# Head attention's prologue in a two-layer attention and mixture-of-experts kernel: where the query rotation runs, and in what steps the first maxima are taken

## Chip, cores and metric

One Trainium2 chip, all 8 cores, no communication between them: each core computes 128 of the 1024 rows of the output. The metric is the device time in microseconds (us) of the slowest core. All times below are of this case's runs and of one profiled execution.

## What is computed

Two layers on x (4 x 256 x 256); every sublayer is added to its input, after a layer norm without weights:

```python
x = x + layer0_attention(norm(x), ctx)          # one head, softmax over 256
x = x + layer0_ffn(norm(x), ...)                # 8 experts, top 2, silu, and a shared expert
x = x + layer1_attention(norm(x), ctx, pos, pos, Wq, Wkv, Wout, bout)
x = x + layer1_ffn(norm(x), ...)                # 8 experts, top 2, gelu, and a shared expert

# layer 1 attention: 32 heads of 8 dimensions
q, (k, v) = x @ Wq, split(ctx @ Wkv)
q, k = rope(q, pos), rope(k, pos)               # x1*cos - x2*sin, x1*sin + x2*cos
w = softmax(q @ k.T / sqrt(8))
x_out = (w @ v) @ Wout + bout
```

## The kernel before

Each core holds its 128 rows (the partitions) and goes through the four sublayers once. Every engine has one hand-written list of instructions, and semaphores order the engines against each other; nothing is scheduled by a program. The change lies in **head attention** (layer 1's attention) and in what runs beside its start.

**The norm in front of it.** VectorE adds the FFN's result (`xb`, L1130), subtracts the mean (`xn_q`, L1136), waits for ScalarE's sum of squares and computes the inverse root `rstd_q` by a guess from the bits (L991, L992) and three Newton pairs (L1141, L1142). The queries' products are made from `xn_q` without the root, so they run beside this chain (L588): three pieces, for groups 0 and 1, groups 2 and 3, and groups 4 to 7. A **group** is four heads; there are G = 8 groups.

**Rotation** (`rotate`, from L282): two products with cosine and sine, then a difference and a sum, then the result is split into a half-precision high part, the same again, and a low part (the rest), which lie in slots of 32 columns for each head (`qa`; for keys `ka`). VectorE rotates query pieces 0 and 1 from PSUM, with the root applied in the two products (L289); ScalarE scales piece 2 into `q_s` (L890) and GpSimd rotates it, and before that both batches of keys. A tile named `turned`, `turn_cos` or `turn_sin` belongs to the rotation.

**Maxima and logits.** The rotated queries are transposed (`queries_turn`, L598) and copied by ScalarE (`take_queries`, L895). For each group, `natural` (L616) makes the 4 x 256 scores with queries on the partitions, VectorE takes their negated maxima straight from PSUM into the slot column `MAXROW` of `qa` (L1167), the group is transposed again with that column (`max_turn`, L626, copied by ScalarE, L899), and `logits` (L638) makes scores minus maximum with the keys on the partitions. ScalarE takes the exponentials (`weights`, L905), and `values` (L654) multiplies them with the values. The keys' operand `kz` is filled by 12 DMAs on SyncE's queue (L349) in three parts, from `kaT`.

TensorE's order is: products of queries, `stirred(2, 4)`, `queries_turn(0)`, a stir, `natural(0)`, `natural(1)`, `queries_turn(1)`, three stirs, `max_turn(0)`, `queries_turn(2)`, `natural(2)`, then for each g: `logits(2g)`, `max_turn(g+1)`, `logits(2g+1)`, `values(g-1)`, `natural(g+3)`. A **stir** (`stirred`, L440) is a product of constants that nobody reads; it keeps TensorE busy.

**Beside it, GpSimd** splits the last FFN's weights into high and low half-precision parts: eight instructions of 128x1280, four `w_h` (an addition of zero, L400) and four `w_l` (a subtraction, L405). The first `w_h` starts as soon as `xn_q` is ready; the rotation of piece 2 and the sum `xb_bout` (L420) come after it, then the other seven. The FFN at the end waits for them (`w1_low`, `w2_low`).

Behind attention, the last norm has a root of its own (L1182, L991, L992, L1187), and the FFN ends the kernel.

## Time and profile before

| | us |
|---|---|
| median of 3 runs (range) | 79.73 (79.59 to 80.00) |
| profiled execution, its own time | 78.95 |
| its span, slowest core (core 5) | 77.2 |
| spans of the 8 cores | 75.2 to 77.2 |
| busy on core 5: TensorE, VectorE, ScalarE, GpSimd | 65.3, 53.3, 43.1, 52.6 |

The span runs from a core's first to its last instruction; 78.95 - 77.2 = 1.75 us of the execution's time lie around it. PE is TensorE, PEld its weight load, DVE VectorE, ACT ScalarE, POOL GpSimd, SP SyncE. L1141 is line 1141 of the kernel. A busy time contains waiting inside an instruction. Tiles named `hid_h` and `hid_l` in the attention stage are the weights' and results' tiles, which reuse the FFN's memory. Columns of a row are explained at its group.

### The profile page before, as it was taken

What the parts mean: (1) busy time and instruction counts of PE and PEld (TensorE: products, weight loads), DVE (VectorE), ACT (ScalarE), POOL (GpSimd) and SP (SyncE); (2) the same over time, 40 slices, a digit from 0 to 9 for tenths busy, and PEclk for the clock granted to TensorE, in tenths of its full rate; (3) what the DMA queues carried; (4) which work ended last, traced back from release to release, by engine and by line L of the source; (5) the groups of instructions that cost most, each with busy time, mean ns of one, the idle gap of its engine ahead of it and who ended that gap; (6) DMA issues with size and microseconds to landing.
All of it is one profiled execution on the core that took longest, in us unless ns stands there. A gap on an engine that the chain in (4) does not pass through costs nothing.

```text
span 77.2 us, 1601 instructions; the slowest of 8 cores (75.2 to 77.2 us)
## 1 busy us (share of the span) xinstructions
PE 65.3 (85%) x548; PEld 42.6 (55%) x548; DVE 53.3 (69%) x175; ACT 43.1 (56%) x106; POOL 52.6 (68%) x65
## 2 busy tenths in 40 slices
PE   3994796699999999997907798999999887999850
PEld 1263251358668689885602374666675434896540
DVE  3577989988898564037899959576924268869820
ACT  3318785599796324228411149687875481596400
POOL 7619169999949999917469999999999200044800
PEclk9999999999999999999999569999999999999998
DMA  0979999999999998953223200000000000000001
GB/s 19 274 167 296 322 285 324 324 301 330 336 283 253 258 268 277 300 179 119 81 56 97 55 0 8 0 0 0 8 0 0 0 0 0 8 0 4 0 0 68
DMA packets 5706, 10.23 MB, mean 133 GB/s; under 512 B 601, under 2 KB 4290, under 8 KB 5698
## 3 DMA queue, kind: packets, MB, share of 16 engines
q1 hardware_dynamic: 5554, 10.09, 44.5%
q8 instruction: 4, 0.07, 0.3%
q10 hardware_dynamic: 144, 0.04, 0.2%
q14 instruction: 4, 0.03, 0.1%
HBM read 9.47 MB, written 0.13 MB: 124 GB/s over the span
## 4 chain that ended last, share of the span: by engine, by line
PE 52%; DVE 26%; ACT 8%; issue 5%; DMA 4%; POOL 1%; DVEq 0%
PE bank L513 12%; PE bank L541 8%; PE bank L654 6%; PE bank L638 5%; DMA tok_s<-in_tok 4%; PE bank L616 4%; DVE newton_q L1141 3%; PE bank L666 2%; PE bank L528 2%; PE bank L440 2%; PE bank L676 2%; ACT hid_h L905 1%; ACT hid_h L937 1%; DVE xn_b L1098 1%; DVE qa L299 1%
## 5 line engine op out<-in xcount | busy, mean ns | idle before, releaser
L440 PE MATMUL bank<-stir 128*128 128x512 f16 x36 | 11.7, 442 | 1.3 <-POOL stir L365 1.3
L1167 DVE TENSOR_REDUCE qa<-bank 128x4 f16<-128x1024 f32 x8 | 9.6, 1227 | 2.9 <-PE bank L616 2.9
L905 ACT ACTIVATE hid_h<-bank 128x512 f32<-128x512 f32 x16 | 9.6, 606 | 2.8 <-PE bank L638 2.8
L400 POOL TENSOR_TENSOR w_h<-w_s,zero 128x1280 f16<-128x1280 f32 x4 | 9.3, 2315 | 2.0 <-DVE xn_q L1136 2.0
L405 POOL TENSOR_TENSOR w_l<-w_s,w_h 128x1280 f16<-128x1280 f32 x4 | 10.5, 2614 | 0.2
L386 POOL TENSOR_TENSOR hid_l<-hid_s,hid_h 128x768 f16<-128x768 f32 (+1 forms) x6 | 9.2, 1556 | 1.3 <-ACT hid_h L793 1.3
L431 POOL TENSOR_TENSOR hid_l<-hid_l 128x128 f16<-128x128 f32 (+1 forms) x6 | 3.3, 561 | 9.8 <-ACT hid_l L944 8.1
L541 PE MATMUL bank<-down_s,act0T 128*128 128x256 f32 (+1 forms) x28 | 6.7, 379 | 0.0
L440 PEld LDWEIGHTS bank<-stir 128*128 128x128 f16 x36 | 3.7, 109 | 4.4 <-issue 1.4
L638 PEld LDWEIGHTS bank<-qmT,kz 128*128 128x128 f16 x64 | 4.5, 100 | 2.9 <-issue 1.0
L793 ACT CAST hid_h<-hid_s 128x768 f16<-128x768 f32 (+1 forms) x8 | 6.0, 778 | 0.0
L638 PE MATMUL bank<-qmT,kz 128*128 128x128 f16 x64 | 5.6, 221 | 0.4
L616 PE MATMUL bank<-kz,qT 128*128 128x512 f16 x16 | 5.1, 414 | 0.2 <-ACT qT L895 0.2
L541 PEld LDWEIGHTS bank<-down_s,act0T 128*128 128x128 f32 (+1 forms) x28 | 5.0, 190 | 0.5
L654 PE MATMUL bank<-hid_h,va 128*32 128x128 f32 x128 | 5.2, 279 | 0.0
L381 POOL TENSOR_TENSOR hid_l<-hid_s,hid_h 128x384 f16<-128x384 f32 x4 | 3.6, 915 | 2.2 <-ACT hid_h L801 2.2
L843 ACT ACTIVATE half<-bank,half_factor 128x384 f32<-128x384 f32 (+1 forms) x5 | 2.8, 561 | 3.8 <-PE bank L513 3.7
L513 PE MATMUL bank<-hid_h,xnT_h_b 128*128 128x384 f16 (+1 forms) x20 | 4.6, 312 | 0.1
L513 PE MATMUL bank<-hid_h,xnT_l_b 128*128 128x384 f16 (+1 forms) x20 | 4.7, 314 | 0.0
L513 PE MATMUL bank<-hid_l,xnT_h_b 128*128 128x384 f16 (+1 forms) x20 | 4.6, 312 | 0.0
L1020 DVE SCALAR_TENSOR_TENSOR both<-half,bank 128x384 f32<-128x384 f32 (+1 forms) x5 | 2.6, 519 | 2.6 <-ACT half L843 2.6
L275 PE MATMUL bank<-xnT_h_c,w_h 128*128 128x128 f16 x20 | 3.6, 219 | 0.4 <-DVE xnT_l_c L1008 0.4
(237 smaller groups left out, 165.7 us busy)
## 6 DMA issues: line engine op xcount, KB each, us to landing
hid_s<-in_hid SPq DMA_DIRECT2D x4, 768.0 KB, 10.4
w_s<-in_w SPq DMA_DIRECT2D x2, 1280.0 KB, 16.3
down_s<-in_down SPq DMA_DIRECT2D x1, 896.0 KB, 17.0
down_s<-in_down SPq DMA_DIRECT2D x1, 768.0 KB, 16.4
att_s<-in_att SPq DMA_DIRECT2D x1, 517.0 KB, 13.2
hid_s<-in_hid SPq DMA_DIRECT2D x1, 448.0 KB, 14.1
ctx_s<-in_ctx SPq DMA_DIRECT2D x1, 257.0 KB, 3.1
att_s<-in_att SPq DMA_DIRECT2D x1, 256.0 KB, 11.6
```

The costliest lines, as they stand in the source:

```text
L386: g.tensor_tensor(hid0_l[:, part], hid0_s[:, part], hid0_h[:, part], ALU.subtract).then_inc(hid0_low[s], 1)
L400: g.tensor_tensor(high, src, zero[:].to_broadcast(list(src.shape)), ALU.add).then_inc(w_high, 1)
L405: g.tensor_tensor(rest_of, src, high, ALU.subtract).then_inc(low, 1)
L440: mm(bank[:, k, 0:512], stir[:, 0:P], stir[:], start=True, stop=True)
L513: last = mm(place, rows["b"][:, c * P:(c + 1) * P], part, start=(kind == 0 and c == 0), stop=(kind == len(kinds) - 1 and c == DC - 1))
L541: last = mm(Y0, act0T[0:m, c], down0_s[0:m, c], start=(c == 0), stop=(c == NC0 - 1))
L616: last = mm(natural_place(g)[:, 2 * k:2 * k + 2], qT1[:, g], kz[:, 2 * k:2 * k + 2, g], start=True, stop=True)
L638: last = mm(logits_place(i)[:, j, t], kz[:, 2 * k + j, g, t * P:(t + 1) * P], qmT[:, g], start=True, stop=True)
L654: last = mm(place[r, at:at + P], va[:, t, HG * g + j], wT[:, (2 * g + j // 2) % WRING, j % 2, t], start=(t == 0), stop=(t == KT - 1))
L793: copy(hid0_h[:, piece0(s, k)], hid0_s[:, piece0(s, k)]).then_inc(hid0_high[s], 1)
L905: act(wT[:, i % WRING].rearrange("p j t q -> p (j t q)"), logits_place(i).rearrange("p j t q -> p (j t q)"), ACT.Exp, scale=SCALE).then_in ...
L1167: v.tensor_reduce(qa[:, HG * g:HG * (g + 1), MAXROW], natural_place(g), X, ALU.max, negate=True).then_inc(nmax_ready, 1)
```

## The change

It edits the first stretch of head attention, and three things beside it.

1. `rotate` applies no root in its products. It forms the rotated row once (two instructions instead of four), and then splits: one instruction writes both high copies, and one the low part; for VectorE these two apply the root (`tensor_scalar`, `scalar_tensor_tensor`). Keys use the same function.
2. VectorE rotates piece 0 alone, then adds `bout` (`xb_bout`). ScalarE scales pieces 1 and 2 (two `activation`s), GpSimd rotates both (six groups), after a wait for VectorE's piece 0.
3. Group 0's maxima are taken in two instructions of two heads; `max_turn(0)` transposes those two heads alone (64 columns), `qmT_half` holds them, and `logits(0)` starts from it. `max_turn(1)` is then the whole group 0, and so on: one more turn in all.
4. VectorE copies piece 2's transposed queries (`qT1_late`) ahead of group 3's maxima; ScalarE did so before.
5. GpSimd's first `w_h` is cut in half, and the other half comes behind the rotations; the additions of zero become copies. `guess_root` is one instruction instead of two.
6. TensorE's stirs are set otherwise: 1 + 1 around the turn of `xn_q` (3 before), 6 + 2 around `queries_turn(0)` (4 + 1), none further on (3).

```diff
-GUESS = float(0x5f3759df + (1 << 30) - (1 << 22))
+GUESS = float(0x5f3759df - (1 << 30) - (1 << 22))
...
             for dst_of, lo in ((co, 0), (si, HALF)):
                 angle = angles[:, lo:lo + HALF].unsqueeze(1).to_broadcast([P, pairs, HALF])
                 dst_of, src_of = (a.rearrange("p (h a) -> p h a", a=HALF) for a in (dst_of, src))
-                if factor is None:
-                    last = engine.tensor_tensor(dst_of, src_of, angle, ALU.mult)
-                else:
-                    last = engine.scalar_tensor_tensor(dst_of, src_of, factor, angle, ALU.mult, ALU.mult)
+                last = engine.tensor_tensor(dst_of, src_of, angle, ALU.mult)
             link(last)
             cp, sp, tp = (a.rearrange("p (h i a) -> p h i a", i=2, a=HALF) for a in (co, si, to))
+            engine.tensor_tensor(tp[:, :, 0], cp[:, :, 0], sp[:, :, 1], ALU.subtract)
+            link(engine.tensor_tensor(tp[:, :, 1], sp[:, :, 0], cp[:, :, 1], ALU.add))
             whole = to.rearrange("p (h d) -> p h d", d=HD)
             parts = dst[:, heads, 0:MAXROW].rearrange("p h (k d) -> p h k d", d=HD)
-            for first, second in ((parts[:, :, 0, 0:HALF], parts[:, :, 0, HALF:HD]), (tp[:, :, 0], tp[:, :, 1])):
-                engine.tensor_tensor(first, cp[:, :, 0], sp[:, :, 1], ALU.subtract)
-                last = engine.tensor_tensor(second, sp[:, :, 0], cp[:, :, 1], ALU.add)
-            link(last)
-            engine.tensor_copy(parts[:, :, high_also], whole)
-            engine.tensor_tensor(parts[:, :, 3 - high_also], whole, parts[:, :, 0], ALU.subtract).then_inc(ready, 1)
+            highs, both_highs = parts[:, :, 0:high_also + 1:high_also], [P, pairs // 2, 2, HD]
+            if factor is None:
+                link(engine.tensor_copy(highs, whole.unsqueeze(2).to_broadcast(both_highs)))
+                last = engine.tensor_tensor(parts[:, :, 3 - high_also], whole, parts[:, :, 0], ALU.subtract)
+            else:
+                link(engine.tensor_scalar(highs, whole.unsqueeze(2).to_broadcast(both_highs), factor, None, ALU.mult))
+                last = engine.scalar_tensor_tensor(parts[:, :, 3 - high_also], whole, factor, parts[:, :, 0], ALU.mult, ALU.subtract)
+            last.then_inc(ready, 1)
...
-                g.tensor_tensor(high, src, zero[:].to_broadcast(list(src.shape)), ALU.add).then_inc(w_high, 1)
+                if n == 0:
+                    g.tensor_copy(high[:, N1 // 2:], src[:, N1 // 2:]).then_inc(w_high, 1)
+                else:
+                    g.tensor_copy(high, src).then_inc(w_high, 1)
...
             pool.wait_ge(xn_ready["q"], 1)
-            high_part(0)
-
-            pool.wait_ge(q_ready, 1)
-            rotate(g, link, 0, q_s, None, trig[:, 0:HD], Q_HEADS[2], qa, 1, qa_ready[2])
-
-            pool.wait_ge(bout_loaded, 16)
-            pool.wait_ge(xb_ready, 1)
-            g.tensor_tensor(xb_bout[:], xb[:], bout_s[:], ALU.add).then_inc(base_ready, 1)
-            low_part(0)
-            for n in range(1, len(splits)):
+            pool.wait_ge(w1_loaded, 16)
+            g.tensor_copy(w1_h[:, 0, 0:N1 // 2], w1_s[:, 0, 0:N1 // 2])
+
+            pool.wait_ge(qa_ready[0], 1)
+            for k in (1, 2):
+                pool.wait_ge(q_ready, k)
+                rotate(g, link, 0, later_queries(k), None, trig[:, 0:HD], Q_HEADS[k], qa, 1, qa_ready[k])
+
+            for n in range(len(splits)):
                 high_part(n)
                 low_part(n)
...
-            act(q_s, QUERIES[2][1], ACT.Identity, scale=rstd["q"][:, 0:1]).then_inc(q_ready, 1)
+            for k in (1, 2):
+                act(later_queries(k), QUERIES[k][1], ACT.Identity, scale=rstd["q"][:, 0:1]).then_inc(q_ready, 1)
...
             for g in range(G):
                 weights(2 * g)
+                if g == 0:
+                    take_max_turn(1)
                 if g + 1 < G:
-                    take_max_turn(g + 1)
+                    take_max_turn(g + 2)
                 weights(2 * g + 1)
...
-                link(v.tensor_scalar(guess[s][:], nhalf[s][:].bitcast(I32), 1, None, ALU.logical_shift_right))
-                link(v.tensor_scalar(to[:].bitcast(I32), guess[s][:], -1.0, GUESS, ALU.mult, ALU.add))
+                link(v.tensor_scalar(to[:].bitcast(I32), nhalf[s][:].bitcast(I32), -0.5, GUESS, ALU.mult, ALU.add))
...
-            for k in range(2):
-                dve.wait_ge(q1_psum, k + 1)
-                rotate(v, link, 0, QUERIES[k][1], rstd["q"][:, 0:1], trig[:, 0:HD], Q_HEADS[k], qa, 1, qa_ready[k])
+            dve.wait_ge(q1_psum, 1)
+            rotate(v, link, 0, QUERIES[0][1], rstd["q"][:, 0:1], trig[:, 0:HD], Q_HEADS[0], qa, 1, qa_ready[0])
+            dve.wait_ge(bout_loaded, 16)
+            v.tensor_tensor(xb_bout[:], xb[:], bout_s[:], ALU.add).then_inc(base_ready, 1)
```

How it moves the instructions, at the two places of which the prediction speaks.

VectorE, the second of its two rotations (the first has the same eight instructions) and the maxima, before (`bank` is PSUM; the words in brackets are semaphores waited for; `dve_step` is VectorE's own link from one instruction to the next):

```order
L289 SCALAR_TENSOR_TENSOR turn_cos<-bank,rstd_q,trig 128x64 [waits q1_psum]
L289 SCALAR_TENSOR_TENSOR turn_sin<-bank,rstd_q,trig 128x64
L295 TENSOR_TENSOR qa<-turn_cos,turn_sin 128x8x4 [waits dve_step]
L296 TENSOR_TENSOR qa<-turn_sin,turn_cos 128x8x4
L295 TENSOR_TENSOR turned<-turn_cos,turn_sin 128x8x4
L296 TENSOR_TENSOR turned<-turn_sin,turn_cos 128x8x4
L298 CAST qa<-turned 128x8x8 [waits dve_step]
L299 TENSOR_TENSOR qa<-turned,qa 128x8x8
L1167 TENSOR_REDUCE qa<-bank 128x4 [waits nat_psum] x8
```

and with the change, its one rotation and what follows:

```order
L286 TENSOR_TENSOR turn_cos<-bank,trig 128x64 [waits q1_psum]
L286 TENSOR_TENSOR turn_sin<-bank,trig 128x64
L289 TENSOR_TENSOR turned<-turn_cos,turn_sin 128x8x4 [waits dve_step]
L290 TENSOR_TENSOR turned<-turn_sin,turn_cos 128x8x4
L298 TENSOR_SCALAR qa<-turned,rstd_q 128x8x16 [waits dve_step]
L299 SCALAR_TENSOR_TENSOR qa<-turned,rstd_q,qa 128x8x8 [waits dve_step]
L1169 TENSOR_TENSOR xb_bout<-xb,bout_s 128x256 [waits bout_loaded]
L1191 TENSOR_REDUCE qa<-bank 128x2 [waits nat_psum]
L1191 TENSOR_REDUCE qa<-bank 128x2
L1197 TENSOR_REDUCE qa<-bank 128x4 [waits nat_psum] x2
L1196 COPY qT<-bank 128x512 [waits qT1_psum,nat_psum]
```

Two rotations of eight instructions have become one of six, the sum `xb_bout` stands behind it, the first maxima are halves, and a copy of 128x512 stands before group 3's maxima.

TensorE, from `queries_turn(1)` on, before (`qT` the transposed queries, `kz` the keys, `qmT` the queries with their maximum):

```order
L598 MATMUL bank<-ident,qa 128x128 [waits kaT_ready,qa_ready1]
L598 MATMUL bank<-ident,qa 128x128
L440 MATMUL bank<-stir 128x512 x3
L626 MATMUL bank<-ident,qa 128x128 [waits qT1_ready,nmax_ready]
L598 MATMUL bank<-ident,qa 128x128 [waits qa_ready2]
L598 MATMUL bank<-ident,qa 128x128 x3
L616 MATMUL bank<-kz,qT 128x512 [waits nmax_ready,kz_ready1,qT1_ready]
L616 MATMUL bank<-kz,qT 128x512
L638 MATMUL bank<-qmT,kz 128x128 [waits qmT_ready]
L638 MATMUL bank<-qmT,kz 128x128 x3
L626 MATMUL bank<-ident,qa 128x128 [waits qmT_ready,nmax_ready]
L638 MATMUL bank<-qmT,kz 128x128 [waits qT1_ready,qmT_ready]
```

and with the change, from `max_turn(0)` on:

```order
L638 MATMUL bank<-ident,qa 64x128 [waits qT1_ready,nmax_ready]
L606 MATMUL bank<-ident,qa 128x128 [waits kaT_ready,qa_ready1]
L606 MATMUL bank<-ident,qa 128x128
L652 MATMUL bank<-qmT_half,kz 128x128 [waits qmT_ready]
L652 MATMUL bank<-qmT_half,kz 128x128 x3
L638 MATMUL bank<-ident,qa 128x128 [waits qmT_ready,nmax_ready]
L626 MATMUL bank<-kz,qT 128x512 [waits nmax_ready,kz_ready1,qT1_ready]
L626 MATMUL bank<-kz,qT 128x512
L652 MATMUL bank<-qmT,kz 128x128 [waits qT1_ready,qmT_ready]
L652 MATMUL bank<-qmT,kz 128x128 x3
L638 MATMUL bank<-ident,qa 128x128 [waits qmT_ready,nmax_ready]
L626 MATMUL bank<-kz,qT 128x512 [waits nmax_ready]
```

The half `max_turn(0)` now stands ahead of `queries_turn(1)` and `logits(0)` ahead of `natural(2)`; `queries_turn(2)` (with its wait for `qa_ready2`) has moved from ahead of `natural(2)` to behind `natural(3)`, just ahead of `logits(2)`.

## Rows read from the trace of the kernel before

**Rows 1.** Cores: span of each and mean granted TensorE clock.
```profile
core 1: 75.2 us, clock 1.000
...
core 5: 77.2 us, clock 0.974
```

**Rows 2.** Chain of waits, core 5 (start us, us, what).
```profile
35.93 1.53 DVE newton_q L1141
```

**Rows 3.** Timeline of VectorE, core 5 (start us, us, engine, line, operation).
```profile
34.68 0.35 DVE L1136 TENSOR_SCALAR xn_q<-xb,less_q 128x256 f32<-128x256 f32 x1
...
35.56 0.15 DVE L991 TENSOR_SCALAR guess_q<-nhalf_q 128x1 int32<-128x1 int32 x1
...
35.93 1.52 DVE L1141 SCALAR_TENSOR_TENSOR newton_q<-rstd_q,nhalf_q 128x1 f32<-128x1 f32 x1
...
37.68 0.22 DVE L1141 SCALAR_TENSOR_TENSOR newton_q<-rstd_q,nhalf_q 128x1 f32<-128x1 f32 x1
...
38.13 0.22 DVE L1141 SCALAR_TENSOR_TENSOR newton_q<-rstd_q,nhalf_q 128x1 f32<-128x1 f32 x1
...
40.14 0.34 DVE L299 TENSOR_TENSOR qa<-turned,qa 128x64 f16<-128x64 f32 x1
...
41.41 0.28 DVE L296 TENSOR_TENSOR turned<-turn_sin,turn_cos 128x32 f32<-128x32 f32 x1
...
42.00 0.79 DVE L299 TENSOR_TENSOR qa<-turned,qa 128x64 f16<-128x64 f32 x1
```

**Rows 4.** Timeline of GpSimd, core 5.
```profile
35.12 2.32 POOL L400 TENSOR_TENSOR w_h<-w_s,zero 128x1280 f16<-128x1280 f32 x1 [2.00 <-DVE xn_q L1136]
39.14 0.40 POOL L287 TENSOR_TENSOR turn_cos<-hid_l,trig 128x128 f32<-128x128 f32 x1 [1.71 <-ACT hid_l L890]
...
41.30 0.34 POOL L298 CAST qa<-turned 128x128 f16<-128x128 f32 x1
...
41.99 0.72 POOL L420 TENSOR_TENSOR xb_bout<-xb,bout_s 128x256 f32<-128x256 f32 x1
...
57.58 2.62 POOL L405 TENSOR_TENSOR w_l<-w_s,w_h 128x1280 f16<-128x1280 f32 x1
```

**Rows 5.** Timeline of TensorE, core 5.
```profile
37.61 1.03 PE L440 MATMUL bank<-stir 128*128 128x512 f16 x4
40.54 0.28 PE L598 MATMUL bank<-ident,qa 128*128 128x128 f16 x2 [1.91 <-DVE qa L299]
...
41.29 1.04 PE L616 MATMUL bank<-kz,qT 128*128 128x512 f16 x4 [0.25 <-ACT qT L895]
...
48.52 0.61 PE L616 MATMUL bank<-kz,qT 128*128 128x512 f16 x2
48.96 0.39 PE L638 MATMUL bank<-qmT,kz 128*128 128x128 f16 x4
```

**Rows 6.** Timeline of TensorE, core 1, the fifth group's maxima products.
```profile
46.58 0.60 PE L616 MATMUL bank<-kz,qT 128*128 128x512 f16 x2
```

**Rows 7.** Stretch of core 5: busy us (PE, PEld, DVE, ACT, POOL), granted clock, DMA share, GB/s.
```profile
42.00:44.00 2.00, 1.48 (x7) 0.50 (x6) 2.00 (x4) 0.37 (x1) 2.00 (x3) 0.62 0.28 72
```

**Rows 8.** Costliest groups: the maxima of the eight groups.
```profile
L1167 DVE TENSOR_REDUCE qa<-bank 128x4 f16<-128x1024 f32 x8 | 9.6, 1227 | 2.9 <-PE bank L616 2.9
```

**Rows 9.** Timeline of ScalarE, core 5: an exponential and a turn's copy in the loop.
```profile
49.38 0.60 ACT L905 ACTIVATE hid_h<-bank 128x512 f32<-128x512 f32 x1 [0.66 <-PE bank L638]
49.88 0.26 ACT L899 COPY qmT<-bank 128x128 f16<-128x128 f16 x1
```

**Rows 10.** Groups by form, GpSimd: copy of rotated keys to half precision.
```profile
L298 POOL CAST ka<-turned 128x256 f16<-128x256 f32 x2 | 0.8, 396 | 0.1
```

**Rows 11.** Timeline of SyncE's queue, core 5.
```profile
34.94 7.36 SPq L349 DMA_DIRECT2D kz<-kaT  x12
```

**Rows 12.** DMA issues: count, size of each, us to landing.
```profile
kz<-kaT SPq DMA_DIRECT2D x8, 32.0 KB, 2.2
```

**Rows 13.** Timeline of VectorE, core 6, the centred rows.
```profile
35.11 0.35 DVE L1136 TENSOR_SCALAR xn_q<-xb,less_q 128x256 f32<-128x256 f32 x1
```

More of the change, by code:

```diff
@@ L118, in xattn_moe_kernel @@
         half_factor, factor2 = sb("half_factor", P, 1), sb("factor2", P, 1)
-        guess = {s: sb(f"guess_{s}", P, 1, dt=I32) for s in norms}
         lg, top8, top2, rest, picked, gate_f, comb = ([sb(f"{n}{i}", P, w) for i in range(2)] for n, w in
@@ L637, in logits @@
                     for t in range(KT):
-                        last = mm(logits_place(i)[:, j, t], kz[:, 2 * k + j, g, t * P:(t + 1) * P], qmT[:, g], start=True, stop=True)
+                        last = mm(logits_place(i)[:, j, t], kz[0:deep, 2 * k + j, g, t * P:(t + 1) * P], rows, start=True, stop=True)
                 last.then_inc(lgT_psum, 1)
```

84 lines of the change are left out of this document (54 added, 30 removed).

## The prediction

> **What bounds the kernel now.** I read the cores first [rows 1]: spans of 75.2 to 77.2 us, and the granted clock of TensorE is 1.000 on core 1 and 0.974 on core 5. Then the chain of waits: behind the FFN it runs through VectorE's own instructions for 7.4 us, and one stands out, 1.53 us for a Newton instruction on 128x1 [rows 2]. The timelines say why. The same Newton instruction takes 0.22 us two lines further on [rows 3]; the long one starts at 35.93 and ends at 37.45, and GpSimd's `w_h`, begun at 35.12, ends at 37.44 [rows 4]. The low part of piece 1 on VectorE (from 42.00, 0.79) ends with GpSimd's `xb_bout` (41.99 + 0.72) in the same way. So a VectorE instruction with two inputs in SBUF waits for the end of the GpSimd instruction in flight. All of this is paid in full: TensorE waits 1.91 us in front of the first transposed queries at 40.54, and the one that it waits for is VectorE's last rotation instruction [rows 5].
>
> Behind `natural(4)`, at 48.52 us [rows 5], the loop is TensorE's: the chain goes from one of its products to the next, while a group costs VectorE 1.23 us [rows 8] and ScalarE two exponentials of 0.60 and a copy of 0.26 [rows 9]. From `natural(4)` to the end of the span it is 77.2 - 48.5 = 28.7 us on core 5 and 75.2 - 46.6 = 28.6 on core 1 [rows 6]. A change in the prologue is therefore worth what it moves `natural(4)`, and the two cores differ ahead of it, not behind: core 5's clock was 0.62 between 42 and 44 us [rows 7], a mix of its levels of 1.2 and 2.4 GHz, after the idle 1.91 us.
>
> **The change, part by part (core 5's times).**
>
> *Root.* `xn_q` starts at 34.68, as before, the wait for the squares ends at 35.37, as before. One guess instruction goes: 35.74 - 35.56, about 0.19 us [rows 3]. The Newton instruction is then due at 35.74. In front of it GpSimd has half a copy, 640 columns from 35.12 on. Nothing shows that form; a copy takes 0.34 us for 128 columns [rows 4] and 0.40 for 256 [rows 10], and by that slope 0.57 for 640; the other end is half of `w_h`, 1.16. It ends between 35.7 and 36.3: 0 to 0.55 us of waiting instead of 1.30. I take 0.1, by the row of the same operation. A pair of Newton steps has a pitch of 38.13 - 37.68 = 0.45, three take 1.35. The root is ready at 37.2 instead of 38.56: **-1.4 us**. That a copy holds VectorE up too is seen once: a sum of 0.18 took 0.28 from 41.41 and ended as GpSimd's copy of 41.30 + 0.34 did [rows 3, 4]. The Trainium skill has the rule for it (SBUF — State Buffer, "SBUF: two separate sides"): the pair of ports is held for a whole instruction, by whoever starts first. The trace agrees.
>
> *Rotation of piece 0.* It began 0.45 behind the last Newton pair's start, at 38.58, and ended at 40.48: 1.90 us with stalls [rows 3]. Now it is six instructions on an unshared SBUF, as GpSimd waits for its end: two products from PSUM (0.2 + 0.28), two sums (0.1 + 0.18), the two highs in one (nothing like it; 0.19 as the old copy, or 0.34 as twice its columns; I take 0.28), the low part 0.27, three links of 0.03: 1.4. `qa_ready0` comes at 38.6 instead of 40.5. TensorE's stirs must be over: they began at 37.61, and now `turn("q")` waits for fewer of them, say 37.4; four of them have a pitch of (1.03 - 0.38) / 3 = 0.22 [rows 5], so six are issued by 38.7. So 0.1 of the 0.5 early us is lost there. From `qa_ready0` to `natural(0)` it is 41.29 - 40.48 = 0.81 [rows 3, 5]; it starts at 39.45, **1.85 us earlier**.
>
> *First maxima.* Before, VectorE came to them only at 42.72, behind piece 1's rotation, which ended at 42.79 [rows 3]. Now `xb_bout` (0.35 to 0.45, from 38.6) is over long before. A pair of products is read 0.64 after its start: first half at 40.1. Half a reduction is between 0.61 and 0.75 (1.227 / 2 [rows 8], and some fixed part); 0.69: 40.8. Hand-over 0.06 [rows 3, 5], transposition 0.2, hand-over, copy 0.26 [rows 9]: `qmT_half` is ready at 41.35.
>
> *GpSimd's rotations.* Before, eight instructions on 128 columns took 42.03 - 39.14 = 2.9 us beside VectorE's [rows 4]. The first now starts behind `xb_bout`, at 38.95; on half the columns, with two sums gone, I take 1.9 us (1.5 to 2.3): `qa_ready1` at 40.85. The second, 2.25 us: `qa_ready2` at 43.1. `queries_turn(1)` thus ends before `qmT_half` is ready, and `logits(0)` goes out at 41.4. A rule of the skill speaks against this move (GPSIMD Engine Reference, "Performance versus the Vector engine"): a two-input operation is 1.96 times as slow there as on VectorE; twice the 1.4 us from above would set `qa_ready1` at 41.7 and take some 0.5 us of the gain. The row of 2.9 us for twice the columns speaks for less, and the sum goes by it.
>
> *The stretch from `logits(0)` to `natural(4)`.* `weights(0)` starts 0.42 behind it (49.38 - 48.96 in the loop), 41.8, and the copy for `max_turn(1)` ends 0.76 later (49.88 + 0.26 - 49.38): 42.55 [rows 5, 9]. `logits(1)` follows at 42.6, `max_turn(2)` and `natural(3)` at 42.9, `queries_turn(2)` at 43.35 (0.25 behind `qa_ready2`). `weights(1)` runs 43.3 to 43.9 behind one more turn. VectorE has reduced groups 0 to 2 by 43.75, waits for the turned queries and copies them (0.45 to 0.7) until 44.35. `values(0)` starts at 44.4 to 44.5, `natural(4)` at 45.1 (45.0 to 45.4). Before, it was 48.52: **-3.4 us**. On core 1, where the clock never fell, the distance from `xn_q` was 12.1 us and would be 10.4: part of core 5's gain is that the low clock has no idle stretch left in front of it.
>
> *What hides at nothing.* The keys' rotations on GpSimd get shorter, but TensorE turns them only behind its last FFN products. The one guess fewer in norms a and b lies beside TensorE's work; in the last norm it lies on the path: **-0.19**. The `kz` transfers are one queue of 12 issues in 7.36 us, 0.61 each [rows 11], and 2.2 us to landing [rows 12]: the fourth has landed at 39.0, the eighth at 41.4, the twelfth at 43.9, against `natural(0)` at 39.45, `natural(2)` at 41.75 and `natural(4)` at 45.1. They hide with 0.3 us to spare; any more gain would meet them. The converted weights: GpSimd comes to the rest at 43.1 with four `w_l` of 2.6 [rows 4] and 3.5 copies of 0.85 to 1.16: over at 57 to 58, 60.2 before. The last norm starts at about 59 now, its products behind it.
>
> **Sum.** Core 5: -3.4 - 0.19 = -3.6. But the slowest core counts, and core 6 starts `xn_q` at 35.11 [rows 13], 0.43 later than core 5: 35.1 + 10.4 + 28.65 - 0.19 = 74.0. I allow 0.1 for cores on which the weights for GpSimd's copy land late and the Newton wait grows. So a span of 74.1 instead of 77.2: -3.1 us. The profiled execution took 78.95 us, 1.75 more than its span, and would take 75.85; the median of the runs is 79.73, 0.78 above it, so I forecast 79.73 - 3.1 = **76.6 us**.
>
> **The rivals.**
> 1. *The clock falls all the same.* For it: cores with the same program had it or not [rows 1], so the margin is narrow. Against it: TensorE now has 1.5 us of idle time between 37.4 and 43, not 4. Price: from `xn_q` to `natural(4)` core 5 took 13.8 us and core 1 12.1, 1.7 at most, 1.3 where it falls in the loop: 77.9 us.
> 2. *The new order is late by its waits.* Five hand-overs between TensorE and ScalarE stand in a row between `logits(0)` and `values(0)`, and `queries_turn(2)` blocks `logits(2)`. If GpSimd takes 2.9 us for each rotation as before, `qa_ready1` comes at 41.85 and `qa_ready2` at 44.75, 1.4 behind the 43.35: a gain of 1.7 to 2, 77.8 us.
> 3. *GpSimd's copies of 1280 columns cost what the additions cost, 2.3.* Then it is busy until 61.8, and the last norm's VectorE instructions, which now begin at 59, wait up to 2.6 us for the last `w_l`: 79.1 us. Against it are both copies seen, at 0.34 and 0.40 us.
> 4. *Slower than before.* All queries but piece 0's hang on GpSimd, which waits for VectorE to finish. It decides from the point where `qa_ready2` comes 3.4 us later than the 43.35 that TensorE can use, at 46.7: its twelve instructions then take 7.8 us, 0.65 each, and not 4.1. The longest rotation instruction in the trace, by a stall, is 0.99 us. At 0.75 each `qa_ready2` comes at 47.95, 1.2 past that point: 79.7 + 1.2 = 80.9 us. For it speaks only that stall.
> 5. *Nothing comes of it*, as another wait (`kz`, the copy in front of group 3's maxima) takes the place: 79.7.
>
> **Numbers.** Forecast 0.65; clock 0.13; late order 0.10; copies 0.04; slower 0.04; nothing 0.04. 0.5% is 0.4 us, about what a measurement of this kernel can tell from no change. Faster by over that: 0.65 + 0.13 + 0.10 + 0.03 of the copies' 0.04 = 0.91. Within it: 0.04. Slower: 0.04 + 0.01, if the copies also hold up more than one instruction: 0.05. The range takes the forecast with its unknown terms (halves and highs 0.3 less, `natural(4)` up to 0.4 later: 75.8 to 77.3) and reaches to the clock and the late order: 75.8 to 78.0.
>
> **What would show it.** Right: the first Newton instruction of `newton_q` at 0.2 to 0.35 us, the low part of piece 0 ending near 38.6, first maxima at 40.1, `natural(4)` near 45.1 on core 5, 28.5 us from there to the end, a granted clock of 1.00 in all stretches from 38 us on, GpSimd's copies under 1.2 us. Wrong: a Newton instruction still above 1 us (then the halved copy isn't short), a wait of TensorE for `qa` in front of `logits(0)` of more than 0.3 us, or `natural(2)` waiting for a DMA.

## The result and the profile after

The changed kernel takes 75.86 us (median of 4 runs, 75.2 to 76.25) against 79.66 for the kernel before beside it: a ratio of 0.9545, 95% interval 0.9497 to 0.9593. That is 3.8 us less by the medians and 3.6 by the ratio; the ratios here leave out executions in which one half of the cores lags the other, so they need not be the quotient of two medians. The forecast was 76.6. The profiled execution took 75.2 us, its longest span is 73.4 us (core 6): 1.8 us lie outside the span, as before.

The cores (span, mean granted clock of TensorE), beside [rows 1]:

```profile
core 1: 73.0 us, clock 1.000
...
core 5: 73.3 us, clock 1.000
core 6: 73.4 us, clock 0.998
core 7: 72.8 us, clock 0.998
```

All eight lie between 72.7 and 73.4 us, where it was 75.2 to 77.2, and the clock is 1.000 or 0.998.

VectorE's timeline on core 5, beside [rows 3]:

```profile
34.90 0.35 DVE L1157 TENSOR_SCALAR xn_q<-xb,less_q 128x256 f32<-128x256 f32 x1
...
35.77 0.15 DVE L1013 TENSOR_SCALAR rstd_q<-nhalf_q 128x1 int32<-128x1 int32 x1
35.96 0.22 DVE L1162 SCALAR_TENSOR_TENSOR newton_q<-rstd_q,nhalf_q 128x1 f32<-128x1 f32 x1
...
38.03 0.29 DVE L298 TENSOR_SCALAR qa<-turned,rstd_q 128x128 f16<-128x128 f32 x1
38.35 0.28 DVE L299 SCALAR_TENSOR_TENSOR qa<-turned,rstd_q,qa 128x64 f16<-128x64 f32 x1
38.55 0.42 DVE L1169 TENSOR_TENSOR xb_bout<-xb,bout_s 128x256 f32<-128x256 f32 x1
40.28 1.29 DVE L1191 TENSOR_REDUCE qa<-bank 128x2 f16<-128x512 f32 x2 [1.31 <-PE bank L626]
```

The first Newton instruction takes 0.22 us (1.52 before), the root is ready at 37.3, the low part of piece 0 ends at 38.63. GpSimd on core 5, beside [rows 4]:

```profile
35.32 0.72 POOL L422 CAST w_h<-w_s 128x640 f16<-128x640 f32 x1 [2.98 <-DVE xn_q L1157]
38.72 0.41 POOL L286 TENSOR_TENSOR turn_cos<-hid_l,trig 128x64 f32<-128x64 f32 x1 [2.68 <-DVE qa L299]
...
40.34 0.30 POOL L296 TENSOR_TENSOR qa<-turned,qa 128x64 f16<-128x64 f32 x1
...
42.58 0.43 POOL L296 TENSOR_TENSOR qa<-turned,qa 128x128 f16<-128x128 f32 x1
...
46.31 1.25 POOL L408 CAST w_h<-w_s 128x1280 f16<-128x1280 f32 x1
...
55.42 2.61 POOL L413 TENSOR_TENSOR w_l<-w_s,w_h 128x1280 f16<-128x1280 f32 x1
```

The copy of 640 columns takes 0.72 us and here ends at 36.04, 0.08 us after the Newton instruction has started, which takes its usual 0.22; the two rotations last from 38.72 to 40.64 and to 43.01; a copy of 1280 columns takes 1.25, and the last `w_l` ends at 58.03 (60.20 before). TensorE on core 5, beside [rows 5]:

```profile
37.60 1.46 PE L447 MATMUL bank<-stir 128*128 128x512 f16 x6
38.90 0.28 PE L606 MATMUL bank<-ident,qa 128*128 128x128 f16 x2
...
39.64 1.04 PE L626 MATMUL bank<-kz,qT 128*128 128x512 f16 x4
41.03 0.24 PE L638 MATMUL bank<-ident,qa 128*64 128x128 f16 x1 [0.36 <-DVE qa L1191]
...
41.63 0.40 PE L652 MATMUL bank<-qmT_half,kz 64*128 64x128 f16 x4
...
42.87 0.40 PE L652 MATMUL bank<-qmT,kz 128*128 128x128 f16 x4 [0.25 <-ACT qmT L920]
...
45.16 0.60 PE L626 MATMUL bank<-kz,qT 128*128 128x512 f16 x2
```

`queries_turn(0)` starts at 38.90 without the idle 1.91 us, `natural(4)` at 45.16 against 48.52. The stretch of core 5 from 42 to 44 us, beside [rows 7], has the clock at 1.00, where it was 0.62:

```profile
42.00:44.00 2.00, 1.75 (x19) 1.02 (x19) 1.88 (x2) 1.40 (x4) 1.77 (x5) 1.00 0.34 87
```

Core 6, the slowest: its copy of 640 columns starts at 35.61, behind the load of `w1`, and its Newton instruction takes 0.37 us; then `natural(0)` waits 0.24 us for `kz`.

```profile
39.85 1.02 PE L626 MATMUL bank<-kz,qT 128*128 128x512 f16 x4 [0.24 <-DMA kz<-kaT]
```

Last, a stage from which the change takes only one instruction, the second of the guess. Before, on core 5, `xc` (attention's result added to its input) and the first product weighted by the gate:

```profile
61.99 0.42 DVE L1175 SCALAR_TENSOR_TENSOR xc<-bank,xb_bout 128x256 f32<-128x256 f32 x1 [1.55 <-PE bank L676]
...
69.46 0.42 DVE L1211 SCALAR_TENSOR_TENSOR hid_l<-hid_h,bank 128x256 f32<-128x256 f32 x1 [0.76 <-PE bank L735]
```

and now:

```profile
58.64 0.42 DVE L1205 SCALAR_TENSOR_TENSOR xc<-bank,xb_bout 128x256 f32<-128x256 f32 x1 [1.55 <-PE bank L690]
...
65.61 0.42 DVE L1241 SCALAR_TENSOR_TENSOR hid_l<-hid_h,bank 128x256 f32<-128x256 f32 x1 [0.40 <-PE bank L752]
```

From the one to the other it is 6.97 us now and was 7.47. The guess accounts for 0.14 of it; for the rest the idle time in front of the weighted product shrinks from 0.76 to 0.40 us. The rows name TensorE as what ended that idle time, but TensorE's last product ahead of it was over 7.14 us behind `xc` before and 7.00 now, so before the change VectorE stood idle for a third of a microsecond more than that product asks for.

### The profile page after: what moved, and what is told of

It is laid out like the page before. It is cut to its first block, busy times and chain, and to the rows that moved or that the text cites. A ratio compares the mean times of both kernels' runs of the same rounds, so it can differ in the third digit from the quotient of the medians.

```text
span 73.4 us, 1593 instructions; the slowest of 8 cores (72.7 to 73.4 us)
## 1 busy us (share of the span) xinstructions
PE 63.6 (87%) x548; PEld 41.8 (57%) x548; DVE 49.6 (68%) x164; ACT 42.6 (58%) x107; POOL 47.7 (65%) x65
## 4 chain that ended last, share of the span: by engine, by line
PE 63%; DVE 15%; DMA 9%; ACT 4%; issue 3%; SPq 2%; DVEq 0%
PE bank L520 12%; PE bank L548 8%; PE bank L668 6%; PE bank L652 6%; DMA tok_s<-in_tok 5%; PE bank L626 4%; DMA kz<-kaT 4%; PE bank L275 3%; PE bank L277 3%; PE bank L276 3%; SPq L354 2%; PE bank L680 2%; PE bank L535 2%; PE bank L690 2%; DVE xn_b L1119 1%
## 5 line engine op out<-in xcount | busy, mean ns | idle before, releaser
L447 PE MATMUL bank<-stir 128*128 128x512 f16 x35 | 10.7, 422 | 1.3 <-POOL stir L370 1.3
L1197 DVE TENSOR_REDUCE qa<-bank 128x4 f16<-128x1024 f32 x7 | 8.5, 1229 | 1.3 <-PE bank L626 1.3
L652 PEld LDWEIGHTS bank<-qmT,kz 128*128 128x128 f16 x60 | 4.0, 98 | 2.3 <-ACT qmT L920 1.0
L626 PE MATMUL bank<-kz,qT 128*128 128x512 f16 x16 | 4.6, 381 | 0.2 <-DMA kz<-kaT 0.2
L408 POOL CAST w_h<-w_s 128x1280 f16<-128x1280 f32 x3 | 3.7, 1250 | 0.0
```

The costliest lines, as they stand in the source:

```text
L447: mm(bank[:, k, 0:512], stir[:, 0:P], stir[:], start=True, stop=True)
L626: last = mm(natural_place(g)[:, 2 * k:2 * k + 2], qT1[:, g], kz[:, 2 * k:2 * k + 2, g], start=True, stop=True)
L652: last = mm(logits_place(i)[:, j, t], kz[0:deep, 2 * k + j, g, t * P:(t + 1) * P], rows, start=True, stop=True)
L1197: v.tensor_reduce(qa[:, HG * g:HG * (g + 1), MAXROW], natural_place(g), X, ALU.max, negate=True).then_inc(nmax_ready, 1)
```

## The experiments

The account to be tested: what GpSimd has in flight when VectorE reaches its Newton instruction decides when the root is ready, and the root, with halves of maxima and moved rotations behind it, decides `natural(4)`. The rivals: the granted clock carries the gain; the new order of the work carries it; and for the last norm, the guess alone. TensorE's stirs, which the change sets otherwise too, were not undone by themselves in any run. Distances below are from `xn_q`'s start to `natural(4)`'s where no other distance is named: 10.25 to 10.26 us on six cores of the changed kernel, 12.12 on core 1 before and 13.84 on core 5.

Core 0 of the kernel before belongs beside them. Its clock was 1.00 in every stretch from 36 to 50 us, like core 1's, and yet it needs 13.07 us. VectorE, TensorE and the stretch from 42 to 44 us:

```profile
42.45 0.79 DVE L299 TENSOR_TENSOR qa<-turned,qa 128x64 f16<-128x64 f32 x1
```

```profile
47.87 0.60 PE L616 MATMUL bank<-kz,qT 128*128 128x512 f16 x2
```

```profile
42.00:44.00 2.00, 1.49 (x9) 0.49 (x7) 1.97 (x4) 0.37 (x1) 2.00 (x4) 1.00 0.40 98
```

Its low part of piece 1 waits for GpSimd's `xb_bout` and ends 8.44 us behind `xn_q`, against 7.49 on core 1; from there to `natural(4)` both cores take 4.63 us. On core 5 the low part ends at 8.11 and the rest takes 5.73. So of the 1.7 us between cores 5 and 1, 0.6 is this wait of VectorE's and 1.1 goes with the clock.

**Which part carries the gain: the guess alone** (`a_guess`). Edit to the kernel before, with the change's constant `GUESS`:

```
-link(v.tensor_scalar(guess[s][:], nhalf[s][:].bitcast(I32), 1, None, ALU.logical_shift_right))
-link(v.tensor_scalar(to[:].bitcast(I32), guess[s][:], -1.0, GUESS, ALU.mult, ALU.add))
+link(v.tensor_scalar(to[:].bitcast(I32), nhalf[s][:].bitcast(I32), -0.5, GUESS, ALU.mult, ALU.add))
```

> The kernel before with the one-step guess alone. My account: in front of the query root VectorE's Newton step waits for GpSimd's addition anyway (35.93 to about 37.4), so one small instruction less there gives 0.0; in the last norm it gives 0.14 to 0.19 us. Expected 79.5 us against 79.7, ratio 0.998, no difference that can be told. Rival (a second tail effect): in the kernel before, 0.41 us stand idle ahead of the first weighted product of the last layer (L1211, 69.05 to 69.46) that are 0.07 in the changed kernel, and the only edit to VectorE's instructions of that stage is this guess; if it brings that too, the time from xc to the first weighted product falls from 7.47 to about 6.96 us and the run is 0.5 us faster, ratio 0.994.

Measured: 78.83 us against 79.64, ratio 0.9897 (0.9843 to 0.995). The rival was right: `xc` to the weighted product is 6.95 to 6.97 us on all eight cores. That is 0.5 of the 0.8 us; the other 0.3 lie within the interval.

```profile
61.78 0.42 DVE L1174 SCALAR_TENSOR_TENSOR xc<-bank,xb_bout 128x256 f32<-128x256 f32 x1 [1.55 <-PE bank L676]
...
68.75 0.42 DVE L1210 SCALAR_TENSOR_TENSOR hid_l<-hid_h,bank 128x256 f32<-128x256 f32 x1 [0.39 <-PE bank L735]
```

**The half copy alone** (`a_half`), in the kernel before; both halves are copies here, not additions:

```
-            high_part(0)
+            g.tensor_copy(w1_h[:, 0, 0:N1 // 2], w1_s[:, 0, 0:N1 // 2])
...
+            g.tensor_copy(w1_h[:, 0, N1 // 2:], w1_s[:, 0, N1 // 2:]).then_inc(w_high, 1)
             low_part(0)
```

> The kernel before, with only GpSimd's first high part changed: a plain copy of 640 columns ahead of the root, the copy of the other 640 after its rotation. My account (VectorE's small two-input step waits until GpSimd's instruction is over): the Newton step takes 0.2 to 0.4 us instead of 1.52, the root is ready 1.2 to 1.3 us earlier and the whole follows: 78.5 us, ratio 0.984 (0.982 to 0.987). Rival A (the wait is not GpSimd's instruction length but something else): Newton stays near 1.5 us, ratio 1.00. Rival B (the clock does it): TensorE's granted clock between 40 and 46 us goes up from the 0.6 to 0.9 of before to 1.00 and the run gains 2 us or more, ratio 0.975 or less.

Measured: ratio 0.962 (0.9555 to 0.9685), about 3.0 us. Both accounts hold at once: Newton takes 0.22 to 0.43 us on all cores, and the clock is 1.00 from 36 to 50 us on seven of eight. Five cores need 10.46 to 10.86 us, two 11.30 and 11.46, the one with the low clock 13.23. The stretch from 42 to 44 us on core 2, then on core 4:

```profile
42.00:44.00 2.00, 2.00 (x8) 0.87 (x7) 1.41 (x2) 0.34 (x1) 1.92 (x3) 0.50 0.40 98
```

```profile
42.00:44.00 2.00, 1.77 (x18) 0.92 (x16) 2.00 (x3) 1.22 (x4) 1.92 (x3) 1.00 0.48 115
```

Core 2 is the one whose `natural(0)` waited longest for `kz` (1.03 us). So against core 1 before, with the clock kept in both, the halved copy brings 1.3 to 1.7 us by itself; on a core like 5 it also brings back the 0.6 us of the other wait and the 1.1 us of the clock. The ratios of `a_half` and `a_guess` multiply to 0.952, the whole change's 0.9545 within the intervals. The two together were not run, and the product does not make the other parts worthless, as the next run shows. `a_half` also meets a wait of its own: on cores 0 and 6 the last norm's `xn_c` takes 0.85 and 1.11 us instead of 0.41 and ends 0.15 us behind GpSimd's last `w_l`. Once attention ends earlier, GpSimd's seven other full-size instructions, three of them still additions, come into its way, much as the prediction's third rival has it.

**The addition back in the changed kernel** (`a_addwhole`):

```
-            g.tensor_copy(w1_h[:, 0, 0:N1 // 2], w1_s[:, 0, 0:N1 // 2])
+            g.tensor_tensor(w1_h[:, 0], w1_s[:, 0], zero[:].to_broadcast([P, N1]), ALU.add).then_inc(w_high, 1)
```

> The changed kernel, with the whole addition of zero (1280 columns, 2.3 us) again ahead of the root instead of the copy of 640. My account: Newton's first step ends where the addition ends, 1.6 to 1.75 us later than in the changed kernel, and all behind it follows: 77.5 us, ratio 0.973. Rival A (the gain came from the moved root and rotations): the root's place does not matter, within 0.3 us of the changed kernel, ratio 0.956. Rival B (the clock): the added idle time of TensorE lowers its granted clock in 40 to 46 us as before the change, and the run loses more than 2 us, ratio 0.98 or more.

Measured: 76.93 us, ratio 0.9674 (0.9624 to 0.9723). On cores 3 and 6, where it starts 0.43 us behind `xn_q`, `natural(4)` is at 11.55, 1.3 us later than in the changed kernel; where `w1` landed late, at 12.0 to 12.2. The clock stayed at 1.00 from 36 to 50 us on all eight cores: in the new order a late root alone does not bring it down. The expectation was 0.6 us too high. Its low part ends 1.49 us later (5.22 against 3.73) but `natural(0)` starts only 1.29 later, because in the changed kernel the turn waits for the last of six stirs, from 38.63 to 38.90 on core 5.

```profile
35.86 1.71 DVE L1163 SCALAR_TENSOR_TENSOR newton_q<-rstd_q,nhalf_q 128x1 f32<-128x1 f32 x1
```

This run also shows that the root is not the whole gain. With it as late as before, the kernel is still 2.6 us faster by the ratio, while `a_half`, which has the early root and little else, is 3.0 us faster, and the whole change brings only 3.6. The two sums overlap, because either part is enough to keep the clock on nearly every core and to end piece 1's wait. With the clock kept on both sides, the root is worth 1.3 us (11.55 against 10.26) and the other parts 0.6 (12.12 against 11.55). Whether it is the order, the moved rotations or the stirs that keep the clock here was not tested.

**The first maxima in one reduction** (`a_maxwhole`):

```
-                    for k in range(2):
-                        v.tensor_reduce(qa[:, 2 * k:2 * k + 2, MAXROW], natural_place(0)[:, 2 * k:2 * k + 2], X, ALU.max, negate=True).then_inc(nmax_ready, 1)
+                    v.tensor_reduce(qa[:, 0:HG, MAXROW], natural_place(0), X, ALU.max, negate=True).then_inc(nmax_ready, 2)
```

> The changed kernel with the maxima of group 0 in one reduction of four heads (1.2 us) instead of two of two heads (0.7 each), all else the same. My account: the first turn of maxima, and logits and exponentials behind it, come 0.5 us later, on the path: 76.35 us, ratio 0.961. Rival: VectorE's train of reductions (0, 1, 2, 3) is the bound of this stage and its sum shrinks by 0.1, or the start of the exponentials has slack: 75.8 us, ratio 0.953 to 0.955.

Measured: ratio 0.9736 (0.9673 to 0.98), 77.59 us. By the ratios that is 1.5 us over the changed kernel, or 1.1 over its control below (0.960), two to three times the 0.5 expected. On cores 3 and 4 `natural(4)` is at 10.85 and 10.86, so 0.6 later: the term itself. On cores 1, 5 and 6 the clock fell to between 0.50 and 0.58 in stretches between 42 and 48 us, and `natural(4)` is at 12.06 to 13.87. Core 5:

```profile
42.00:44.00 2.00, 1.87 (x13) 0.89 (x13) 0.97 (x2) 1.34 (x4) 1.84 (x4) 0.68 0.17 44
44.00:46.00 2.00, 2.00 (x16) 1.45 (x14) 1.35 (x2) 0.77 (x2) 2.00 (x2) 0.50 0.04 8
```

So the clock had been kept with little in hand. On the cores that lost it `natural(0)` was late as well (4.85, 5.68 and 6.45 us behind `xn_q`, against 4.73), but it was at 5.63 on core 0, which kept its clock: lateness there does not settle it alone.

**VectorE rotates the second piece again** (`b_dve_two`): its rotation stands behind piece 0's on VectorE, and GpSimd's loop and ScalarE's copies are `for k in (2,)`.

> The changed kernel with VectorE rotating the second piece too (as before the change), GpSimd the third alone. My account: VectorE's second rotation (0.9 to 1.4 us behind the first, whose low part ends at 3.73 us behind xn_q) and the sum of 0.42 run to about 5.5 us behind xn_q, past the 5.38 at which the first reduction can start, so natural(4) comes 0.1 to 0.3 us later; GpSimd ends 2 us earlier, which nothing waits for: 76.1 us, ratio 0.957. Rival A (the second piece's turn is on the path and VectorE delivers it sooner): natural(2) and natural(4) come up to 0.3 us earlier, ratio 0.952. Rival B (the two engines' two-input steps exclude one another at this size): VectorE's second rotation stretches to 1.9 us or more, 76.6 us, ratio 0.963.

Measured: ratio 0.9714 (0.9655 to 0.9772). On cores 0 and 7 `natural(4)` is at 10.50, 0.25 later than in the changed kernel, in the range expected; VectorE's second rotation ends at 5.38, its first reduction starts at 5.64. Beside GpSimd's rotation of 128 columns VectorE's low parts take 0.43 and 0.41 us there instead of 0.28, so rival B holds in part. Core 7:

```profile
40.04 0.41 DVE L299 SCALAR_TENSOR_TENSOR qa<-turned,rstd_q,qa 128x64 f16<-128x64 f32 x1
40.37 0.41 DVE L1169 TENSOR_TENSOR xb_bout<-xb,bout_s 128x256 f32<-128x256 f32 x1
40.71 1.28 DVE L1191 TENSOR_REDUCE qa<-bank 128x2 f16<-128x512 f32 x2
```

By the ratios the run lost 0.9 us on the control, and most of that is not this term: on cores 1 and 4 `kz` landed up to 4.4 and 5.1 us after its issue and the clock fell.

**GpSimd starts without waiting for VectorE** (`b_early`): `pool.wait_ge(qa_ready[0], 1)` left out ahead of its rotations.

> The changed kernel without GpSimd's wait for the end of VectorE's first rotation: GpSimd's rotation starts as soon as ScalarE has copied the queries, at about 38.2, beside VectorE's rotation. My account (two-input steps of the two engines exclude one another): VectorE's last two or three steps (0.19 to 0.29 us each) are stretched or wait, qa's low part comes 0.3 to 0.6 us later, and so do natural(0) and all behind it: 76.3 us, ratio 0.959. Rival (they overlap freely when the operands are this small): the low part stays at 3.73 us behind xn_q, GpSimd's rotations end 0.6 us sooner, time as the control or 0.1 better.

Measured: ratio 0.9561 (0.9497 to 0.9626), the changed kernel in the same group 0.960. The rival was right: on five cores the low part ends 3.73 or 3.74 us behind `xn_q` as before, on the other three 3.83 to 4.06, and those are cores with a late copy. Core 0, VectorE and then GpSimd:

```profile
38.48 0.29 DVE L299 SCALAR_TENSOR_TENSOR qa<-turned,rstd_q,qa 128x64 f16<-128x64 f32 x1
38.68 0.52 DVE L1168 TENSOR_TENSOR xb_bout<-xb,bout_s 128x256 f32<-128x256 f32 x1
```

```profile
38.38 0.29 POOL L286 TENSOR_TENSOR turn_cos<-hid_l,trig 128x64 f32<-128x64 f32 x1 [2.22 <-ACT hid_l L907]
38.63 0.29 POOL L286 TENSOR_TENSOR turn_sin<-hid_l,trig 128x64 f32<-128x64 f32 x1
```

VectorE's low part (two inputs in SBUF) runs its 0.29 us beside GpSimd's product; `xb_bout` takes 0.52 instead of 0.42. At this size the wait that the change puts in protects nothing that can be measured.

**Control, no copy ahead of the root, earlier release.** `ctl` is the changed kernel again:

> The changed kernel itself once more, as the control for the small differences of this group: 75.9 us, ratio 0.953 (0.949 to 0.959).

`c_none` leaves the copy of 640 columns out of its place and copies all 1280 behind the rotations:

> The changed kernel without any copy of GpSimd's ahead of the root: the whole high part is copied behind its rotations. My account: where the load of w1 lands late, the copy of 640 columns starts late and holds up VectorE's root (0.15 us on core 6 and 0.41 on core 7 of the changed kernel's profile, up to 0.45 on cores of the run with the whole maxima); with no copy there the first rotation begins 2.41 us behind xn_q on all eight cores and the slowest cores gain that: 75.6 us, ratio 0.950, 0.2 to 0.4 us under the control. Behind it GpSimd's splits end some 0.6 us later, at about 58.8, still ahead of their reader at 61.4: no cost. Rival (the copy fills a hole and its delay costs in the tail): same as the control or slower.

`b_split` releases the first reduction by the first matmul:

```
                     last = mm(natural_place(g)[:, 2 * k:2 * k + 2], qT1[:, g], kz[:, 2 * k:2 * k + 2, g], start=True, stop=True)
-                last.then_inc(nat_psum, 1)
+                    if g == 0:
+                        last.then_inc(nat_psum, 1)
+                if g:
+                    last.then_inc(nat_psum, 1)
```

> The changed kernel with the first reduction released by the first of the two matmuls of natural(0) instead of by both. My account: the first turn of maxima and the exponentials are on the path, each of these matmuls is about 0.21 us, so natural(4) comes 0.15 to 0.2 us earlier: 75.7 us, ratio 0.951. Rival (VectorE's reductions 1, 2 and 3 then bound the stage, or TensorE is full from 42 us on): natural(4) within 0.05 us of 10.26 behind xn_q, no difference.

Measured: `ctl` 0.960 (0.9521 to 0.9679), `c_none` 0.9555 (0.9489 to 0.9621), `b_split` 0.951 (0.944 to 0.9579). Their intervals overlap, so only the rows decide, and the 0.2 to 0.4 us expected of `c_none` is not shown. In `c_none` the rotation begins at 2.41 to 2.42 us on all eight cores (2.41 to 2.94 in `ctl`), and GpSimd's later splits hold nothing up. In `b_split` `natural(4)` is at 10.03 to 10.05 us on cores 0 and 3 and `xc` at 23.50 to 23.52 against 23.72: the 0.21 of one matmul, in full. What spreads `natural(4)` over the cores in all of them is mostly `kz`; `xn_q` itself starts up to 1 us apart on them. Core 4 of `ctl`, slowest at 74.8 us, has `natural(0)` at 6.88 instead of 4.73, and 1.84 us of that is a wait for `kz`. From issue to landing its `kz` copies took, and then those of core 3:

```profile
DMA to landing us min/median/max: 2.0/2.3/4.6
```

```profile
DMA to landing us min/median/max: 1.9/2.0/2.3
```

**`w2` loaded behind `kz`** (`f_w2late`), against that spread:

```
-            sp.dma_start(w2_s[:], w2_in.rearrange("(k p) n -> p k n", p=P)).then_inc(w2_loaded, 16)
-            sp.dma_start(b2_s[:], b2_in).then_inc(b2_loaded, 16)
...
                     sp.dma_start(kz[r, j, gs], kaT[r, gs]).then_inc(kz_ready[part], 16)
+            sp.dma_start(w2_s[:], w2_in.rearrange("(k p) n -> p k n", p=P)).then_inc(w2_loaded, 16)
+            sp.dma_start(b2_s[:], b2_in).then_inc(b2_loaded, 16)
```

> The changed kernel with the loads of w2 and b2 (1280 KB and 9 KB) issued behind the twelve copies into kz instead of ahead of them. My account: natural(0) comes 4.73 us behind xn_q where kz lands in time, and up to 6.88 us (core 4 of the control) where the weights still stream over the same queue when kz is issued (landing 4.6 us at worst, against 1.9 to 2.4 elsewhere); with w2 behind kz no kz copy takes over 2.4 us, natural(0) is at 4.73 to 4.95 on all eight cores, and the slowest core gains 0.3 to 1 us: 75.5 us, ratio 0.949. w2 is then issued at about 42.5 us and lands by 49, ahead of its split at 50.4. Rival A (it is not w2 but w1, or the fabric, that makes kz late): landings up to 3 us and more remain, time as the control. Rival B (w2 comes late): GpSimd's split of w2 idles for DMA, TensorE's down-projection waits for w_l, 76.5 us or more.

Measured: 78.66 us against 79.8, with no ratio; in nearly all its executions the cores lie as far apart as in the profiled one. The lowest, 76.87, is no better than the control's median of 76.56. The first half came true: `natural(0)` at 4.74 on six cores, 4.98 at most; only the later `kz` copies still took up to 3.8 and 3.9 us on cores 3 and 6. Then the clean cores split in two: 72.6 us on cores 1 and 4, 75.4 on cores 0 and 5, whose `natural(4)` came just as early. TensorE on core 0:

```profile
50.55 0.33 PE L652 MATMUL bank<-qmT,kz 128*128 128x128 f16 x3
52.86 0.22 PE L652 MATMUL bank<-qmT,kz 128*128 128x128 f16 x1 [1.98 <-issue]
```

It stops for 1.98 us, from 50.88 on, after the third of four like matmuls, and the profile names no releaser. Ahead of the stop `w2` was moving, 370 GB/s in 48 to 50 us; it was over by 50.5, and within the stop next to nothing moves:

```profile
48.00:50.00 2.00, 2.00 (x43) 1.37 (x43) 1.62 (x2) 1.64 (x5) 2.00 (x1) 1.00 1.07 370
```

```profile
51.00:52.00 1.00, 0.00 (x0) 0.00 (x0) 1.00 (x2) 0.00 (x0) 0.00 (x0) 1.00 0.04 5
```

But one packet of a queue for instructions passes just as `w2` ends, between 50.0 and 50.5 us:

```profile
q8 instruction: 1, 0.02, 12.7%
```

In the changed kernel the same packet passes on core 0 between 45.0 and 45.5 us, and on all eight cores between 43.5 and 46.0:

```profile
q8 instruction: 1, 0.02, 11.8%
```

The profiles of this run and of the next, which has the same edit, have sixteen cores between them. On ten of them this packet passes at 49.5 us or later, and on these ten TensorE stops at this one matmul, for 0.88 to 2.55 us, and goes on 1.9 to 3.1 us behind the packet. On the other six it passes by 48.0, and TensorE does not stop there. So the reading is that a block of TensorE's instructions comes late, behind the stream of `w2`, and that the engine stands still until it has it. That queue 8 is TensorE's own is read from this agreement alone. Neither rival named this.

**All three edits together** (`f_best`):

> Three edits to the changed kernel together: w2 and b2 loaded behind the kz copies, no copy of GpSimd's ahead of the root, the first reduction released by the first matmul. My account: they are independent and add up; natural(4) 10.05 us behind xn_q on all cores (10.26 to 12.4 before), slowest span about 35.2+10.05+28.1 = 73.3 and typical 73.0, 75.2 us, ratio 0.944, under the changed kernel's 0.9545 to 0.960. Rival (the spread over cores comes from the start of xn_q, not from kz and w1): 75.7, ratio 0.951 as with the split release alone.

Measured: 79.05 us median, lowest 77.54, no ratio. It inherits the stop: `natural(4)` at 10.04 to 10.06 on cores 4, 5, 6 and 7, but `xc` at 26.7 to 27.1 on three of them and at 23.51 on core 5, which has the shortest span of all profiles here, 72.2 us. Six of its cores stop as above, so the edit of `w2` spoils it. The release and the late copy together, without that edit, were not run.

**The idle time in front of the weighted product** (`d_pad`): the kernel of `a_guess` and, behind the last reduction,

```
+            for _ in range(4):
+                link(v.memset(spare_v[:], 0.0))
```

> The kernel before with the one-step guess, and four memsets of one column on VectorE (linked as the removed instructions were) behind the last reduction, where VectorE has time: VectorE's first weighted product is then again as many instructions from the program's start as before. Account A (the 0.41 us idle ahead of it hang on where that instruction stands in VectorE's program): xc to the first weighted product back at about 7.35 to 7.5 us, ratio 0.995. Account B (the idle time comes from the guess's own place in the last norm, through what it moves on the other engines): it stays at 6.96 us, ratio 0.990 as with the guess alone.

Measured: `xc` to the weighted product is 7.32 to 7.34 us on all cores. Account A holds: four short instructions 14 us earlier bring back 0.37 us of the 0.51, all but the guess's own 0.14. The ratio is 1.0001 (0.9963 to 1.0038), more than A expected. In the profiled execution `w1` landed late and the addition began 1.28 to 3.26 us behind `xn_q` on seven cores (0.43 to 0.76 before); that this made the difference is likely, not shown. Core 3 of the same run, VectorE and then GpSimd, shows one thing more:

```profile
37.13 0.18 DVE L296 TENSOR_TENSOR turned<-turn_sin,turn_cos 128x32 f32<-128x32 f32 x1
37.35 2.20 DVE L298 CAST qa<-turned 128x64 f16<-128x64 f32 x1
39.47 0.21 DVE L299 TENSOR_TENSOR qa<-turned,qa 128x64 f16<-128x64 f32 x1
```

```profile
37.16 2.34 POOL L400 TENSOR_TENSOR w_h<-w_s,zero 128x1280 f16<-128x1280 f32 x1 [4.47 <-DMA w_s<-in_w]
```

GpSimd's addition came 3.3 us late, behind `w1`, and this time it is a CAST with one input that takes 2.20 us and ends at 39.55, as the addition does (39.50).

## Why the prediction was right, and where it was not

*Root and copy.* The mechanism holds: the Newton instruction waits for GpSimd (1.52 us, 1.71 with the addition back in time, 0.22 to 0.64 with the copy). The copy of 640 columns was put at 0.57 us and takes 0.72, of 1280 at 0.85 to 1.16 and takes 1.25, a little over the 1.2 named as a sign of being right: the slope from two small copies was too flat. It cost 0 on six cores, 0.15 on core 6 and 0.4 on core 7, against the 0.1 taken. The sentence that a VectorE instruction with two inputs in SBUF waits was too narrow, as `d_pad` shows with a CAST of one input, and too wide, as `b_early` shows with a low part that did not wait; in `b_dve_two` the like instruction was held up by some 0.15 us. By the Trainium skill (SBUF — State Buffer, "SBUF: two separate sides") the pair of ports is held for a whole instruction; the long waits agree, the 0.29 us of `b_early` does not show it.

*Rotation of piece 0.* 1.4 forecast, 1.32 measured (37.31 to 38.63). The stirs held the turn back by 0.27 where 0.1 was allowed; `natural(0)` came 4.74 us behind `xn_q` against 4.77.

*GpSimd's rotations.* 1.9 and 2.25 forecast, 1.92 and 2.40 measured. The Trainium skill (GPSIMD Engine Reference, "Performance versus the Vector engine") has a two-input operation 1.96 times as slow there; twice VectorE's 1.32 would be 2.6 us, an estimate by that page. The trace has 1.92, 1.45 times. `b_dve_two` prices the move at 0.25 us in favour of the change.

*First maxima and the stretch behind.* `natural(4)` was forecast 10.4 us behind `xn_q` and is at 10.26, so 3.6 us nearer than before on core 5 (3.4 forecast). Undoing the halves costs 0.6 us by the rows. One sign that the prediction had put down for being wrong did come, a wait of TensorE for `qa` of more than 0.3 us in front of `logits(0)`: it is 0.36 us, ahead of `max_turn(0)`. The sign was badly chosen, since the prediction's own times contain that wait (`natural(0)` and `natural(1)` over at 40.5, the first maxima at 40.8).

*The clock.* It stayed at 1.00 in every stretch from 36 to 50 us, on all cores. The first rival did not occur in this kernel, but it was near: with 0.6 us more of waiting it fell on three cores. The prediction named the clock's part of the gain but gave it no term, and its rival priced the clock by the whole difference between cores 5 and 1, 1.7 us. Read beside core 0, that is 1.1 for the clock and 0.6 for VectorE's wait in the low part of piece 1. Core 1, which had neither, shows what the rest brought, 12.12 to 10.26, so 1.9 us; core 5 gained 3.6. That is why `a_half` alone gave 3.0 us and `a_addwhole` 2.6: each gets back the clock on nearly all cores, and that wait. Against the best cores of `a_half` (10.46 to 10.86) the place where the root is applied, the moved rotations, the halves and the guess together bring 0.2 to 0.6 more ahead of `natural(4)`.

*What hides at nothing: `kz`.* This step failed. "They hide with 0.3 us to spare" holds on cores where the weights have landed. On core 6 the longest landing is 2.7 us, not 2.2, and `natural(0)` waited 0.24, on core 7 it waited 0.54. It was one of the chain's steps on the slowest core, and in `ctl` it cost 1.8 us on core 4. That the result met it so mildly is in part luck: the same kernel as `ctl` came to a ratio of 0.960, not 0.9545. The step took its landing time as a median where the slowest of four transfers counts.

*The last norm.* The term of -0.19 was mis-sized: it measured -0.51 on every core, 0.14 for the guess and 0.37 for the idle time that went with it. That is nearly half of what the forecast was short by.

*Sum.* Forecast span 74.1, measured 73.4: 0.42 less behind `natural(4)` (28.04 on core 6 against 28.46; 0.32 of it the last norm), 0.2 because no core started `xn_q` later than 34.92 where 35.1 was assumed, and 0.05 ahead of `natural(4)` (10.45 on core 6 against 10.4 and the allowance of 0.1). In medians it is 76.6 against 75.86.
